# Loading x on two DMA queues instead of one

## The chip, the cores and the metric

The kernel runs on all 8 cores of one Trainium2 chip, one image of the batch on each. The cores exchange nothing. A run's time is the device time of the slowest core, in microseconds (us). Each core has TensorE (PE in the profile), VectorE (DVE), ScalarE (ACT), GpSimd (POOL) and SyncE (SP); SP computes nothing and issues DMAs. SP and ACT each issue DMAs on a queue of their own, which the profile calls q1 (SP) and q10 (ACT), and 16 DMA engines carry both.

## The reference

x is 8 x 128 x 128 x 256 in float32, so a core gets 128 x 128 positions ("tokens") of 256 channels, 16 MB. Two layers follow each other, each with a group normalisation (32 groups) and a residual:

```
x = x + L0(_gn(x))      # channel attention: s = p q over all tokens (256x256), softmax, product with q
x = x + L1(_gn(x))      # covariance of a 48x48 crop, Newton-Schulz root, mean, two 256x256 layers -> sigmoid gate * x
```

What bears on this case: the first layer needs the Gram matrix of all 16384 tokens (256x256) and the channel sums before anything else can be computed, so no later work starts until all of x has been loaded and multiplied. Statistics, softmax, crop, root and gate are then a long chain on small matrices, and at the end each token is multiplied by one 256x256 matrix and stored.

## The kernel before

x stays in SBUF for the whole program, in the tile `xs`: 128 partitions (rows h), 128 columns w, 256 channels. The first stage runs over 32 groups of four columns (`AG = 4`), in the order `GROUP_ORDER`. They are loaded by 19 DMAs (`LOADS`, line 39): loads 0 to 3 bring one group each (512 KB), loads 4 to 16 two groups each (1024 KB; load 4 has groups 4 and 5, load 8 has groups 12 and 13), and loads 17 and 18 one group each. SP issues all of them in order at the program's head (lines 291 and 292), each with a semaphore of its own, `x_in[i]`. After load 7 it also issues three small DMAs: `b1c` and `b2c`, which gather 256 single floats each, and `gam`, one float spread over 128 partitions. When the loads are issued, SP waits for groups 20 to 27 and turns them by DMA (line 304), then loads the two weights and goes on to turns and stores.

Each group passes three engines. ACT waits for the group's load and casts it to float16, the high half (line 401, a copy of line 371); DVE subtracts it from x to get the low half (line 550), and for the odd groups from 1 to 23 also adds x to a running sum (line 555); PE multiplies the halves into the Gram matrix (lines 895 and 896, four pairs of matmuls in a group), and for the other groups forms the channel sums as well (line 888, four matmuls). A ring of four slots (`HL = 4`) holds the halves, so ACT and DVE may run at most four groups ahead of PE, except in groups 20 to 27, which have slots of their own. Before the first group PE runs 24 matmuls on constants (line 882). After group 31 comes `e["gram"]`, on which ACT copies G0 to `e0` (line 405) and the chain starts.

At the program's end ACT issues 13 stores (lines 472 and 476) on its queue, beside those of SP (line 320).

Of the kernel before, what the change touches and what calls it, by code (L numbers as in the profile page):

```python
# [37 lines left out]
ALONE = (0, 1, 2, 3, GROUPS - 2, GROUPS - 1)  # L38
LOADS = [(GROUP_ORDER[g] * AG, AG if g in ALONE else CT) for g in range(GROUPS) if g in ALONE or g % 2 == 0]
LOAD_OF = [sum(i in ALONE or i % 2 == 0 for i in range(g + 1)) - 1 for g in range(GROUPS)]  # L40
KEPT = range(GROUPS - HL - KEEP, GROUPS - HL)

RING_PAIRS = [GROUP_ORDER[g] * (AG // 2) + i for g in range(GROUPS - HL, GROUPS) for i in range(AG // 2)]
# [86 lines left out]
def build(nc, x, gamma, w1, b1, w2, b2, out):  # L130
    x_rows = x.rearrange("b h w c -> (b h) w c")
# [4 lines left out]
    with ctx:  # L136
        def sb(name, shape, dt=f32):
            return ctx.enter_context(nc.sbuf_tensor(name, shape, dt))

        def sem(name):  # L140
            return ctx.enter_context(nc.semaphore(name))


        xs = sb("xs", [P, NT, C])
# [73 lines left out]
        x_in = [sem(f"x_in{i}") for i in range(len(LOADS))]  # L218
# [54 lines left out]
        def half_of(g):  # L273

            return keep[:, g - KEPT[0]] if g in KEPT else hl[:, g % HL]

        def ring_before(g):

            return g - HL - KEEP if g >= KEPT[-1] else g - HL

# [4 lines left out]
        def group_x(g):  # L285
            t0 = GROUP_ORDER[g] * AG
            return xs[:, t0:t0 + AG, :]

        @block.sync
        def _(sp):  # L290
            for i, (t0, n) in enumerate(LOADS):
                sp.dma_start(xs[:, t0:t0 + n, :], x_rows[:, t0:t0 + n, :]).then_inc(x_in[i], 16)
                if i == 7:
                    sp.dma_start(b1c[:, :], b1.rearrange("(k p) -> p k", p=P),
                                 allow_slow_non_contiguous=True).then_inc(small_in, 16)
                    sp.dma_start(b2c[:, :], b2.rearrange("(k p) -> p k", p=P),
                                 allow_slow_non_contiguous=True).then_inc(small_in, 16)
                    sp.dma_start(gam[:, :], gamma.rearrange("(a n) -> a n", a=1).broadcast_to([P, 1])).then_inc(small_in, 16)
            for gr in KEPT:
                t0 = GROUP_ORDER[gr] * AG  # L300
                sp.wait_ge(l_done, gr + 1)
                if gr in DVE_SUMS:
                    sp.wait_ge(accd_done, DVE_SUMS.index(gr) + 2)
                sp.dma_start_transpose(xs[:, t0:t0 + AG, :].bitcast(f16).rearrange("p t (b h) -> p (t b) h", h=P),
                                       half_of(gr).rearrange("p t c -> p (t c)")).then_inc(turned_kept, 16)
            sp.wait_ge(turned_kept, 16 * KEEP)
            sp.wait_ge(gram_read, KEPT[-1] + 1)
            sp.dma_start(w1c, tap1).then_inc(weights_in, 16)
            sp.dma_start(w2c, tap2).then_inc(weights_in, 16)
            for s in range(len(STAGED_PAIRS) // 2):  # L310
                t0 = 2 * STAGED_PAIRS[2 * s]
                sp.wait_ge(sl_done, 2 * s + 2)
                sp.dma_start_transpose(xs[:, t0:t0 + AG, :].bitcast(f16).rearrange("p t (b h) -> p (t b) h", h=P),
                                       stage[:, s % STAGES].rearrange("p q t c -> p (q t c)")).then_inc(turned[s % STAGES], 16)
            done = 0
            for n in LATE_STORES:
                done += n
                sp.wait_ge(late_done, done)
                t0 = 2 * LATE_PAIRS[done - n]
                sp.dma_start(out_rows[:, t0:t0 + 2 * n, :], xs[:, t0:t0 + 2 * n, :]).then_inc(stored_late, 16)  # L320
            sp.wait_ge(stored_late, 16 * len(LATE_STORES))
            sp.wait_ge(stored_early, 16 * (EARLY // 2))
# [47 lines left out]
        def _(act):  # L370
# [23 lines left out]
            fill = filling(R=r_step, T=t_step, E=e_step, S=s_step)  # L394


            for gr in range(GROUPS):
                act.wait_ge(x_in[LOAD_OF[gr]], 16)
                if gr >= HL and gr not in KEPT:
                    act.wait_ge(gram_read, ring_before(gr) + 1)  # L400
                copy(half_of(gr)[:, :, 0:C], group_x(gr)).then_inc(h_done, 1)
# [19 lines left out]
            for i, (u, m) in enumerate(CROPMM):  # L421
                row, rows = UNITS[u]
                n, c_0, cn = rows * CROP, row * CROP // NJ, rows * CROP // NJ
# [45 lines left out]
            for i in range(0, POOL_EARLY, 2):  # L469
                act.wait_ge(shifted_pool, i + 2)  # L470
                t0 = 2 * EARLY_PAIRS[i]
                act.dma_start(out_rows[:, t0:t0 + 4, :], xs[:, t0:t0 + 4, :]).then_inc(stored_early, 16)
                if i < DVE_EARLY:
                    act.wait_ge(shifted_dve, i + 2)
                    t0 = 2 * EARLY_PAIRS[POOL_EARLY + i]
# [3 lines left out]
        def _(dve):  # L479
# [65 lines left out]
            for gr in range(GROUPS):  # L545
                x_g = group_x(gr)
                dve.wait_ge(h_done, gr + 1)
                if gr >= HL and gr not in KEPT:
                    dve.wait_ge(gram_read, ring_before(gr) + 1)
                tt(half_of(gr)[:, :, C:2 * C], x_g, half_of(gr)[:, :, 0:C], ALU.subtract).then_inc(l_done, 1)  # L550
                if gr in DVE_SUMS:
                    dve.wait_ge(x_in[LOAD_OF[gr]], 16)
                    dve.wait_ge(accd_done, DVE_SUMS.index(gr) + 1)
# [237 lines left out]
        def _(pe):  # L791
            mm = nc.tensor.matmul

            def free_bank(n):

                before = BANK_BEFORE[n]
                if before is not None:
                    _, kind, i = ALL_STEPS[before]
                    pe.wait_ge(dict(R=r_copied, T=lT_done, E=early_done)[kind], i + 1)
# [260 lines left out]
```

## Time and profile before

| | us |
|---|---|
| median of 3 runs (226.5 to 246.05) | 229.54 |
| the profiled execution | 227.06 |
| its span on the slowest core, core 3 | 225.1 |
| spans of the other cores | 220.5 to 224.3 |

The span is the time from the first to the last instruction of one core; the profiled execution's own time is 2.0 us longer, which lies around it. In the profile's lines "line engine op out<-in" names the source line, the engine, and the tiles written and read; the bracket or last column has the idle time before it and what ended that. An engine's name with a q (SPq, ACTq) is its sequencer, which issues DMAs; the duration there is how long the issue took, not the transfer. PE is busy for 89% of the span, DVE for 74%, ACT for 45%, but these are means over stages with different limits.

### The profile page before, as it was taken

Reading aid. Unit: us, or ns where it says so; the run is one execution under the profiler, and the core shown is the slowest. Engines: PE = TensorE matmul, PEld = TensorE weight load, DVE = VectorE, ACT = ScalarE, POOL = GpSimd, SP = SyncE. Lnnn points to the kernel's source line nnn. Section 1 sums busy time; section 2 is a strip of 40 time slices with the busy share of each in tenths; the row PEclk is TensorE's granted clock in tenths of the full one; section 3 lists DMA queues with packets and bytes.
Section 4 is the critical chain, followed back from the end, with each engine's and each line's share of the span. In section 5 each row is a group of like instructions: output and inputs, shape, how many; then the busy total and the mean of one; then the engine's idle time right before and its main releaser. Section 6 shows DMA issues by size and latency. Waiting matters only on the chain.

```text
span 225.1 us, 3692 instructions; the slowest of 8 cores (220.5 to 225.1 us)
## 1 busy us (share of the span) xinstructions
PE 201.1 (89%) x1468; PEld 141.9 (63%) x1468; DVE 166.3 (74%) x299; ACT 102.4 (45%) x153; POOL 41.4 (18%) x48
## 2 busy tenths in 40 slices
PE   2778969999999869987999199999999999999991
PEld 2334423444445757523759078899998888888881
DVE  4579959999922988798917956666667999995451
ACT  4345536756702594699909457778652000000000
POOL 2000000000000101100000101000007999996000
PEclk9999996999999999999999769999999999999999
DMA  7999599999999940000040699999996999999995
GB/s 175 272 314 333 209 316 325 346 330 298 208 206 191 188 120 3 0 1 0 3 93 0 125 180 210 208 204 154 225 166 124 371 337 343 336 347 340 352 361 205
DMA packets 62817, 47.95 MB, mean 213 GB/s; under 512 B 55632, under 2 KB 56144, under 8 KB 61136
## 3 DMA queue, kind: packets, MB, share of 16 engines
q1 hardware_dynamic: 60928, 40.90, 72.9%
q10 hardware_dynamic: 1872, 6.82, 8.7%
q8 instruction: 11, 0.18, 0.3%
q14 instruction: 6, 0.05, 0.1%
HBM read 17.30 MB, written 16.78 MB: 151 GB/s over the span
## 4 chain that ended last, share of the span: by engine, by line
PE 51%; DVE 8%; ACT 5%; issue 1%; DVEq 0%
PE TP L824 15%; PE G L824 8%; PE ROW L824 6%; PE X L824 4%; PE G L841 4%; PE MAT L824 4%; ACT parts L371 2%; DVE kept L498 2%; PE COL L849 2%; PE X L841 2%; ACT kept L429 2%; PE G L957 2%; PE G L958 1%; DVE parts L660 1%; PE ROW L855 1%; DVE kept L658 1%
## 5 line engine op out<-in xcount | busy, mean ns | idle before, releaser
L895 PE MATMUL G<-parts 128*128 128x512 f16 x96 | 37.7, 393 | 1.5 <-DVE parts L550 1.5
L371 ACT ACTIVATE parts<-xs 128x1024 f16<-128x1024 f32 x24 | 24.5, 1052 | 22.4 <-DMA xs<-in_x 19.8
L550 DVE TENSOR_TENSOR parts<-xs,parts 128x1024 f16<-128x1024 f32 x24 | 28.4, 1219 | 7.8 <-ACT parts L371 7.8
L896 PE MATMUL G<-parts 128*128 128x384 f16 x96 | 32.1, 335 | 0.0
L371 ACT ACTIVATE kept<-xs 128x512 f16<-128x512 f32 (+1 forms) x44 | 28.4, 701 | 7.2 <-DMA xs<-kept 3.6
L498 DVE TENSOR_TENSOR kept<-xs,kept 128x512 f16<-128x512 f32 x36 | 23.0, 687 | 4.4 <-ACT kept L371 3.8
L365 POOL TENSOR_TENSOR xs<-xs,kept 128x512 f32<-128x512 f32 x14 | 17.8, 1271 | 29.6 <-ACT xs L371 29.6
L824 PE MATMUL TP<-wsp,xs 128*128 128x256 f16 x180 | 21.8, 272 | 0.0
L895 PEld LDWEIGHTS G<-parts 128*128 128x128 f16 x96 | 9.6, 100 | 15.6 <-issue 4.6
L824 PEld LDWEIGHTS TP<-wsp,xs 128*128 128x128 f16 x180 | 17.6, 99 | 2.6
L824 PE MATMUL G<-wf,xs 128*128 128x256 f16 x156 | 18.2, 273 | 0.0
L367 POOL TENSOR_TENSOR xs<-xs,kept 128x512 f32<-128x512 f32 x14 | 17.8, 1271 | 1.1
L371 ACT ACTIVATE xs<-TP 128x512 f32<-128x512 f32 (+2 forms) x21 | 13.7, 680 | 8.8 <-PE TP L824 5.8
L824 PE MATMUL TP<-wf,xs 128*128 128x256 f16 x144 | 16.7, 273 | 0.0
L824 PEld LDWEIGHTS G<-wf,xs 128*128 128x128 f16 x156 | 15.3, 98 | 1.8
L824 PEld LDWEIGHTS TP<-wf,xs 128*128 128x128 f16 x144 | 14.1, 98 | 1.6
L555 DVE TENSOR_TENSOR accd<-accd,xs 128x1024 f32<-128x1024 f32 x12 | 14.6, 1217 | 0.0
L345 POOL TENSOR_TENSOR r0col<-vecol,nhalf 128x2 f32<-128x2 f32 x1 | 0.7, 711 | 74.4 <-DVE vecol L507 74.4
L896 PEld LDWEIGHTS G<-parts 128*128 128x128 f16 x96 | 9.6, 100 | 5.7 <-issue 0.7
L895 PE MATMUL G<-kept 128*128 128x512 f16 x32 | 12.2, 381 | 0.0
L660 DVE TENSOR_TENSOR parts<-kept,parts 128x432 f16<-128x432 f32 (+1 forms) x12 | 10.1, 845 | 2.0 <-ACT parts L371 1.9
L787 DVE TENSOR_TENSOR xs<-G,kept 128x512 f32<-128x512 f32 x13 | 9.0, 692 | 3.3 <-PE G L824 3.1
(241 smaller groups left out, 342.3 us busy)
## 6 DMA issues: line engine op xcount, KB each, us to landing
xs<-in_x SPq DMA_DIRECT2D x13, 1024.0 KB, 22.6
out<-xs SPq DMA_DIRECT2D x18, 512.0 KB, 7.8
out<-xs ACTq DMA_DIRECT2D x13, 512.0 KB, 8.5
xs<-in_x SPq DMA_DIRECT2D x6, 512.0 KB, 8.7
kept<-in_L_conv_w SPq DMA_DIRECT2D x2, 256.0 KB, 3.6
out<-xs SPq DMA_DIRECT2D x2, 256.0 KB, 3.4
xs<-kept SPq DMA_TRANSPOSE x26, 5.1
b1c<-in_L_conv_b SPq DMA_DIRECT2D x1, 1.0 KB, 20.3
```

Of the source, the lines that this page charges most:

```text
L365: g.tensor_tensor(dst, dst, both_rows(alpha), ALU.mult).then_inc(scaled_pool, 1)
L367: g.tensor_tensor(dst, dst, both_rows(beta), ALU.add).then_inc(shifted_pool, 1)
L371: copy = lambda o, i: nc.scalar.activation(o, i, ACT.Copy)
L498: tt(staged(i)[:, :, C:2 * C], xs[:, t0:t0 + 2, :], staged(i)[:, :, 0:C], ALU.subtract).then_inc(sl_done, 1)
L550: tt(half_of(gr)[:, :, C:2 * C], x_g, half_of(gr)[:, :, 0:C], ALU.subtract).then_inc(l_done, 1)
L555: tt(acc, acc, x_g, ALU.add).then_inc(accd_done, 1)
L660: tt(ghl[:, m, :, 1, c_0:c_0 + cn], g.rearrange("p c j -> p j c"), ghl[:, m, :, 0, c_0:c_0 + cn], ALU.subtract).then_inc(gl_done, 1)
L787: tt(xs[:, 2 * q:2 * q + 2, :], obanks[i % OBANKS][:, :].rearrange("p (t c) -> p t c", t=2), both_rows(beta), ALU.add).then_inc(late_done, 1)
L824: last = mm(ps[:, t * C:(t + 1) * C], part(k, a)[:, 2 * q + t, :], w[:, k, b, :], start=(j == 0), stop=(j + 1 == len(terms)))
L841: last = [mm(ps[m], lhs[:, k, m * P:(m + 1) * P], rhs[:, k, :], start=(k == 0), stop=(k == KB - 1)) for m in range(KB)]
L895: mm(G0[:, :], h[:, 0:P], h, **io)
L896: last = mm(G1[:, 0:3 * P], h[:, P:C], h[:, P:2 * C], **io)
```

## The change

ACT issues every second load (1, 3, 5, ..., 17, nine of them) on its own queue, ahead of its first group; SP issues the other ten. Nothing else is changed: sizes, destinations, semaphores and the order in which groups are used stay.

```diff
--- before.py
+++ after.py
@@ -38,6 +38,7 @@
 LOAD_OF = [sum(i in ALONE or i % 2 == 0 for i in range(g + 1)) - 1 for g in range(GROUPS)]
+ACT_LOADS = range(1, len(LOADS), 2)
 KEPT = range(GROUPS - HL - KEEP, GROUPS - HL)
@@ -289,7 +290,8 @@
             for i, (t0, n) in enumerate(LOADS):
-                sp.dma_start(xs[:, t0:t0 + n, :], x_rows[:, t0:t0 + n, :]).then_inc(x_in[i], 16)
+                if i not in ACT_LOADS:
+                    sp.dma_start(xs[:, t0:t0 + n, :], x_rows[:, t0:t0 + n, :]).then_inc(x_in[i], 16)
                 if i == 7:
                     sp.dma_start(b1c[:, :], b1.rearrange("(k p) -> p k", p=P),
@@ -394,6 +396,9 @@
             fill = filling(R=r_step, T=t_step, E=e_step, S=s_step)
 
 
+            for i in ACT_LOADS:
+                t0, n = LOADS[i]
+                act.dma_start(xs[:, t0:t0 + n, :], x_rows[:, t0:t0 + n, :]).then_inc(x_in[i], 16)
             for gr in range(GROUPS):
                 act.wait_ge(x_in[LOAD_OF[gr]], 16)
```

SP at the program's head, before the change. `128x1024` is a load of one group, `128x2048` of two; the rows are in issue order.

```order
L292 DMA xs<-in_x 128x1024 x4
L292 DMA xs<-in_x 128x2048 x4
L294 DMA b1c<-in_L_conv_b 128x2x1
L296 DMA b2c<-in_L_conv_b 128x2x1
L298 DMA gam<-in_L_conv_gamma 128x1
L292 DMA xs<-in_x 128x2048 x9
L292 DMA xs<-in_x 128x1024 x2
L304 DMA_TRANSPOSE xs<-kept 128x16x128 x8
```

The same place of SP with the change.

```order
L294 DMA xs<-in_x 128x1024 x2
L294 DMA xs<-in_x 128x2048 x2
L296 DMA b1c<-in_L_conv_b 128x2x1
L298 DMA b2c<-in_L_conv_b 128x2x1
L300 DMA gam<-in_L_conv_gamma 128x1
L294 DMA xs<-in_x 128x2048 x5
L294 DMA xs<-in_x 128x1024
L306 DMA_TRANSPOSE xs<-kept 128x16x128 x8
```

Four loads (0, 2, 4, 6) now stand ahead of the three small DMAs in SP's queue, and behind them load 8 and five others; before, eight stood ahead of them.

ACT at the program's head, before the change.

```order
L371 UNCONDITIONAL_BRANCH
L371 ACT_TABLE_LOAD
L371 ACTIVATE parts<-xs 128x4x256 x20
L371 ACTIVATE kept<-xs 128x4x256 x8
L371 ACTIVATE parts<-xs 128x4x256 x4
```

The same place of ACT with the change.

```order
L371 UNCONDITIONAL_BRANCH
L401 DMA xs<-in_x 128x1024 x2
L401 DMA xs<-in_x 128x2048 x6
L401 DMA xs<-in_x 128x1024
L373 ACT_TABLE_LOAD
L373 ACTIVATE parts<-xs 128x4x256 x20
L373 ACTIVATE kept<-xs 128x4x256 x8
L373 ACTIVATE parts<-xs 128x4x256 x4
```

Nine DMA issues stand ahead of ACT's table load and of its first group.

## Rows read from the trace of the kernel before

**Rows 1.** Spans of the cores, and their mean granted TensorE clock.

```profile
core 1: 222.1 us, clock 0.992
...
core 3: 225.1 us, clock 0.977
```

**Rows 2.** Timeline of ACT, core 3: start us, us, what, [idle before <-releaser].

```profile
4.49 1.06 ACT L371 ACTIVATE parts<-xs 128x1024 f16<-128x1024 f32 x1 [2.39 <-DMA xs<-in_x]
8.12 1.06 ACT L371 ACTIVATE parts<-xs 128x1024 f16<-128x1024 f32 x1 [2.58 <-DMA xs<-in_x]
...
15.17 2.00 ACT L371 ACTIVATE parts<-xs 128x1024 f16<-128x1024 f32 x2 [2.22 <-DMA xs<-in_x]
18.22 2.00 ACT L371 ACTIVATE parts<-xs 128x1024 f16<-128x1024 f32 x2 [1.04 <-DMA xs<-in_x]
...
24.27 2.01 ACT L371 ACTIVATE parts<-xs 128x1024 f16<-128x1024 f32 x2 [0.81 <-DMA xs<-in_x]
31.21 2.00 ACT L371 ACTIVATE parts<-xs 128x1024 f16<-128x1024 f32 x2 [4.94 <-DMA xs<-in_x]
33.71 2.00 ACT L371 ACTIVATE parts<-xs 128x1024 f16<-128x1024 f32 x2 [0.49 <-DMA xs<-in_x]
...
38.90 1.06 ACT L371 ACTIVATE parts<-xs 128x1024 f16<-128x1024 f32 x1 [1.05 <-PE G L896]
...
42.36 1.06 ACT L371 ACTIVATE parts<-xs 128x1024 f16<-128x1024 f32 x1 [0.46 <-PE G L896]
43.65 2.00 ACT L371 ACTIVATE kept<-xs 128x1024 f16<-128x1024 f32 x2 [0.23 <-DMA xs<-in_x]
46.49 2.00 ACT L371 ACTIVATE kept<-xs 128x1024 f16<-128x1024 f32 x2 [0.83 <-DMA xs<-in_x]
...
71.75 0.60 ACT L371 ACTIVATE e<-G 128x512 f32<-128x512 f32 x1 [1.01 <-PE G L896]
```

**Rows 3.** DMA packets of core 3: from 15 to 19 us, then from 22 to 26 us.

```profile
DMA packets 177, 1.31 MB, mean 328 GB/s; under 512 B 17, under 2 KB 17, under 8 KB 17
...
DMA packets 695, 0.46 MB, mean 115 GB/s; under 512 B 639, under 2 KB 639, under 8 KB 639
```

**Rows 4.** Stretches of core 3: length, busy (instructions) by engine, PEclk, DMA, GB/s.

```profile
28.00:31.50 3.50, 3.47 (x21) 1.52 (x20) 1.98 (x2) 0.28 (x1) 0.00 (x0) 1.00 0.98 314
31.50:33.50 2.00, 0.00 (x0) 0.00 (x0) 1.20 (x2) 1.72 (x2) 0.00 (x0) 1.00 0.99 315
33.50:38.00 4.50, 4.42 (x17) 1.83 (x18) 4.50 (x6) 3.06 (x3) 0.00 (x0) 0.62 0.99 324
38.00:42.00 4.00, 4.00 (x25) 1.78 (x22) 4.00 (x5) 2.12 (x2) 0.00 (x0) 1.00 1.00 338
```

**Rows 5.** Timeline of ACT, core 1: group 12, and the copy after the Gram matrix.

```profile
30.65 2.00 ACT L371 ACTIVATE parts<-xs 128x1024 f16<-128x1024 f32 x2 [4.35 <-DMA xs<-in_x]
...
69.50 0.60 ACT L371 ACTIVATE e<-G 128x512 f32<-128x512 f32 x1 [1.01 <-PE G L896]
```

**Rows 6.** Timeline of SP's issues, core 3, and one of them alone.

```profile
0.81 3.96 SPq L292 DMA_DIRECT2D xs<-in_x  x8
4.82 0.76 SPq L294 DMA_DIRECT2D b1c<-in_L_conv_b  x1
5.62 1.05 SPq L296 DMA_DIRECT2D b2c<-in_L_conv_b  x1
6.72 1.83 SPq L298 DMA_DIRECT2D gam<-in_L_conv_gamma  x1
8.59 22.61 SPq L292 DMA_DIRECT2D xs<-in_x  x11
...
8.59 3.39 SPq L292 DMA_DIRECT2D xs<-in_x  x1
```

**Rows 7.** The first instruction of ACT on core 3, timeline.

```profile
0.81 1.28 ACT L371 ACT_TABLE_LOAD   x1 [0.81 <-PEq L1046]
```

**Rows 8.** The page's DMA queues and issues: queue, packets, MB; what, count, size, us to landing.

```profile
q10 hardware_dynamic: 1872, 6.82, 8.7%
...
out<-xs ACTq DMA_DIRECT2D x13, 512.0 KB, 8.5
...
b1c<-in_L_conv_b SPq DMA_DIRECT2D x1, 1.0 KB, 20.3
```

**Rows 9.** DMA queues of core 3 from 193 to 200 us: packets, MB, share.

```profile
q1 hardware_dynamic: 340, 1.23, 53.0%
q10 hardware_dynamic: 307, 1.13, 48.6%
```

**Rows 10.** Later places of core 3: the chain of waits, SP's turns, PE's first crop product.

```profile
81.11 1.29 ACT V L413 x4
...
47.18 30.92 SPq L304 DMA_TRANSPOSE xs<-kept  x8
...
88.76 1.44 PE L929 MATMUL X<-xs,wsp 128*128 128x432 f16 x6
```

## The prediction

> **What bounds the kernel now.** I read the spans of the cores first (core 3 is the slowest, 225.1 us [rows 1]; the profiled execution took 227.06, 2.48 under the median of 229.54 and 0.56 over the lowest run), then the first stage alone, since the change touches only loads, then what waits for it.
>
> The timeline of ACT shows when each load of the first stage lands, because ACT waits for it each time [rows 2]: one-group loads from 4.49 us on, load 4 at 15.17, load 5 at 18.22, load 7 at 24.27. Then comes one long gap: load 8 (groups 12 and 13) lands only at 31.21, 6.94 us after load 7. The four steps from there to load 12 at 43.65 take 12.44 us, 3.11 each. So 3.83 us are lost between loads 7 and 8, and the DMA packets say to what [rows 3]: at 15 to 19 us, 177 packets move 1.31 MB; at 22 to 26 us, 695 packets, 639 of them under 512 B, move 0.46 MB. These are `b1c`, `b2c` and `gam`, which stand in the queue between load 7 and load 8.
>
> PE follows: it has nothing to do from 31.5 to 33.5 us, and then works at a mean granted clock of 0.62 until 38, a fall from the 2.4 GHz level to 1.2 GHz for part of that stretch [rows 4]. After that it is busy without a break, and ACT waits for PE's ring (38.90, 42.36; two groups in 3.46 us) [rows 2]. From group 12 on nothing but this work sets the end of the stage: from ACT's start on group 12 to the copy of the finished Gram matrix it takes 71.75 - 31.21 = 40.54 us on core 3 [rows 2], and 69.50 - 30.65 = 38.85 us on core 1 [rows 5]. The 1.69 between them I put down to the clock. All later work waits for the Gram matrix, so a microsecond there is a microsecond of the whole, on every core.
>
> **The issues.** ACT's nine issues: SP's first eight took 3.96 us, 0.50 each [rows 6], so nine take 4.5 and end at 5.3; the table load of 1.28 [rows 7] then ends at 6.6. In SP's queue an issue can block: load 8's took 3.39 us, as did its successors about as long as a landing [rows 6]. That happens when much is outstanding. Count what a DMA puts on each of the 16 engines: 13 stores of ACT made 1872 packets [rows 8], 144 each, that is 128 rows and 16 semaphore writes, 9 for an engine; a load of 128 rows counts 9 as well. `b1c` and `b2c` have 256 floats, 17 for an engine, `gam` 128, so 9: 43 together. SP had four loads and these three outstanding (79) when load 8 made it wait. ACT's nine loads are 81, in a queue of its own: most should go in without a wait, and load 0 or 1, which share the bandwidth now, will have landed by about 8.1 [rows 2], after 6.6. Cost of the issues: nothing, covered by that wait. If the cover went (issues at twice the price, 9 us), the first group would start 2.6 us late, which the stall below covers in turn.
>
> **The order of arrival**, the term that counts. Both queues have work from 0.8 us on. When they compete, they share evenly: among the stores, from 193 to 200 us, SP's queue had 340 packets and ACT's 307 [rows 9]. The packet records under these sums, read one by one, change queue after every single packet wherever an engine has work from both. I take this for the loads: one packet from each in turn, whatever its size.
>
> - Loads 0 to 7 advance in pairs and are all there at about 24.3, as now. Load 4 comes with load 5 at 18.2, 3.05 later than 15.17 [rows 2].
> - Now SP's queue has 43 small packets for each engine, 4 bytes each, and then load 8. ACT's has loads 9, 11, 13, 15, 17: five times 9 = 45. One small packet for one 8 KB row: **while the 43 small ones pass, 43 of ACT's 45 pass**, and load 8 has not begun. It then has the engines nearly alone.
> - So load 8 lands when loads 0 to 7 (6 MB), ACT's other five (4.5 MB) and itself (1 MB) are in: 11.5 MB. Before, 11 MB were in at 43.65 (load 12) and 12 MB at 46.49 [rows 2]; halfway is 45.07.
> - The 3.83 us that the small packets cost may be hidden now, since large ones run between them, or not at all. I take half, 1.9: load 8 at 43.2. Bounds: 41.2 and 45.1.
>
> ACT's start on group 12 moves from 31.21 to 43.2, **12.0 us**. PE has run out of work well before: by the pair of 3.46 us [rows 2], groups 4 to 11, which start 3.05 later than now, end some 3 us later than 31.5, about 34.5. It then idles for ten microseconds and starts again at the lower clock. That fall is in core 3's 40.54 already; I take the same for a longer idle stretch, with 2 us more or 1.7 less as bounds. Loads 10, 12, 14, 16 and 18 follow from SP's queue alone at 3.11 each, and loads 9 to 17 of ACT are there by then. No later stall follows: a load of SP's is wanted only every second pair, 6.9 us apart, and comes 3.1 us after the last.
>
> What else moves: SP turns groups 20 to 27 (47.18, held 30.92 us, to 78.1), needed at 88.76 by the crop [rows 10]; group 27 is now ready about 12 us later but so is the crop. `b1c`, `b2c` and `gam` land near 39 and have their first reader after 81.11 [rows 10]. Both cost nothing.
>
> **Sum:** 227.06 + 12.0 (load 8) + 0 (issues) + 0 (turns) = **239.0 us**, 4% over the median and 5% over the profiled execution. The small packets at their two bounds give 237.1 and 241.0, with the clock's 235.4 to 243.
>
> The Trainium skill's page "DMA: Bandwidth & Descriptors", section "Queues, rings and completion order", says that an engine goes round the queues but takes a whole packet of typically 9 to 17 descriptors before it changes. The rows on the stores do not show turns that long; the rival of long turns says what they would do here.
>
> **Rivals.**
>
> 1. Long turns. If an engine serves a whole DMA's share from one queue before it changes, the three small DMAs cost three turns, not 43: loads 9, 11 and 13 pass, then load 8 (and perhaps load 15 before it). It lands at 10 to 11 MB; 11 MB is 43.65, 10 MB is 3.11 less, 40.5 [rows 2], less the 1.9: 38.6 to 41.8. That is 7.4 to 10.6 us late, 234.5 to 237.7. For it: the small DMAs gather single floats, and the stores I judged by have no such ones.
> 2. No starving. If small packets cost the SP queue no turn, loads 8 and 9 share what comes after 24.3 and land together at 33.71 less the 3.83 or part of it, 29.9 to 33.7. The group pairs from 4 on run without a gap from 18.2: four pairs of 3.46 reach 32.0. So group 12 starts between 32.0 and 33.7, 0.8 to 2.5 later than 31.21; without PE's idle stretch the 1.69 of the clock are saved: -0.9 to +2.5, **226 to 229.6 us**, not slower. It decides if load 8 lands by 33.7. For it: the even shares [rows 9] were of equal packets, and by bytes a 4-byte one is nothing. The Trainium skill's same page, section "Issuing engines are not separate DMA queues", says that a second issuing engine only saves the time to issue, which would leave the time as it was.
> 3. ACT held. If the space that blocked SP is shared between queues, ACT issues its last load only when most of the first eight are in, near 20 us, and starts group 0 there. Sixteen pairs at 3.46 and the two steps ahead of PE make 20 + 55.4 + 2.4 = 77.8 at least, against 71.75: +6 or more alone, and within 239 if load 8 is late as well. Against it: 81 packets for an engine are about what SP had outstanding before it waited.
> 4. Faster. With rival 2, and loads 0 and 1 not slowed by each other, group 4 starts at 15.17 as now and the idle 2 us and the 1.69 go: 223.4. Against it: a pair that shares the engines must end together.
>
> **How the numbers follow.** Turns of one packet with the stall: 0.66, 239. Rival 1: 0.12. Rival 3 alone: 0.05. Rival 2: 0.14. Rival 4: 0.03. The range 234 to 243 takes the first three (0.83, less the edges): 0.8. A measurement of this kernel tells about 2% from no change. Slower by over 2%: 0.83; within 2%: 0.14; faster: 0.03.
>
> **What would show it.** In the profile after: nine ACTq issues of about 0.5 us from 0.8 on; ACT's start on group 12 at 41 to 45 us with some 10 us of idle time before it that a DMA ended; ACT's starts on the two groups of load 9 right behind, without a wait; the small DMAs landing near 39; ACT's queue empty by then; PE idle from about 35 to 46 and at the lower clock after. Group 12 at 32 to 34 would be rival 2, at 38.6 to 41.8 rival 1; an issue of ACT of several microseconds and a first group after 10 us, rival 3. The prediction fails if the engines do not take turns by packet.

## The result, and the profile after

| | before | after |
|---|---|---|
| median, us | 228.02 (4 runs, 226.32 to 246.05) | 245.15 (4 runs, 243.06 to 263.52) |
| the profiled execution | 227.06 | 244.86 |
| its span on the slowest core | 225.1, core 3 | 242.6, core 2 |

The change makes the kernel **slower by 7.5%**: a ratio of 1.0747, with a 95% interval of 1.0585 to 1.091. (Some executions of every kernel, 246.05 and 263.52 us among these, take many microseconds longer, with a lower granted clock on the cores of one die or both; all ratios here leave them out.) Forecast were 239.0 us, range 234 to 243. The direction came as forecast, and so did the way in which load 8 is starved; the size did not: 17.8 us between the profiled executions instead of 12.0, and the median lies above the range.

The timeline of ACT on core 2, the slowest (start us, us, what, [idle before <-releaser]), answers [rows 2]:

```profile
0.82 6.55 ACTq L401 DMA_DIRECT2D xs<-in_x  x9
7.40 1.28 ACT L373 ACT_TABLE_LOAD   x1 [7.40 <-issue]
8.69 2.00 ACT L373 ACTIVATE parts<-xs 128x1024 f16<-128x1024 f32 x2
11.60 2.10 ACT L373 ACTIVATE parts<-xs 128x1024 f16<-128x1024 f32 x2 [0.91 <-DMA xs<-in_x]
18.10 3.90 ACT L373 ACTIVATE parts<-xs 128x1024 f16<-128x1024 f32 x4 [4.41 <-DMA xs<-in_x]
24.80 3.90 ACT L373 ACTIVATE parts<-xs 128x1024 f16<-128x1024 f32 x4 [2.81 <-DMA xs<-in_x]
44.38 3.90 ACT L373 ACTIVATE parts<-xs 128x1024 f16<-128x1024 f32 x4 [15.68 <-DMA xs<-in_x]
...
85.89 0.60 ACT L373 ACTIVATE e<-G 128x512 f32<-128x512 f32 x1 [1.01 <-PE G L901]
```

Loads now arrive in pairs, at 11.6 (loads 2 and 3), 18.1 and 24.8. Where load 8 came 6.94 us after load 7, it comes 19.58 after loads 6 and 7: at 44.38 instead of 31.21 us. ACT stands idle for 15.68 us before it. The row of four activations behind it has no wait inside: load 9, ACT's, had long been there.

DMA packets of core 2 in three stretches show what passed meanwhile (packets; then by queue: packets, MB, share of 16 engines; q1 is SP's, q10 ACT's). From 12 to 20 us:

```profile
q10 hardware_dynamic: 180, 1.33, 50.9%
q1 hardware_dynamic: 181, 1.35, 47.9%
```

From 24 to 36 us:

```profile
DMA packets 1089, 3.96 MB, mean 330 GB/s; under 512 B 602, under 2 KB 602, under 8 KB 613
...
q10 hardware_dynamic: 544, 3.94, 93.3%
q1 hardware_dynamic: 544, 0.00, 2.5%
```

From 40 to 44 us:

```profile
q1 hardware_dynamic: 171, 1.28, 95.9%
q10 hardware_dynamic: 7, 0.01, 0.6%
```

These are the lines to learn from. From 24 to 36 us the two queues had exactly the same number of packets, 544, and ACT's moved 3.94 MB with them and SP's none. The bytes come at 330 GB/s; before, 22 to 26 us had 115 [rows 3]. But they are those of loads that nobody waits for yet. The records under these sums, taken one by one in the order of their starts, show it closer: on core 7 from 25.5 to 38 us, over 1,056 packets, SP's count is never more than 2 ahead of ACT's or 1 behind; on core 2 the two differ by 10 at most, over 16 engines. (The records name the queue of a packet, not its engine.) From 40 us on ACT's queue is empty and load 8 comes alone.

Stretches of core 2 answer [rows 4] (length, busy by engine PE, PEld, DVE, ACT, POOL, then PEclk, DMA share, GB/s):

```profile
28.00:34.50 6.50, 6.39 (x36) 2.91 (x34) 4.90 (x5) 0.70 (x1) 0.00 (x0) 1.00 0.93 318
34.50:47.00 12.50, 0.25 (x4) 0.11 (x4) 1.53 (x2) 2.62 (x3) 0.00 (x0) 0.66 0.99 328
47.00:53.00 6.00, 6.00 (x24) 2.29 (x20) 6.00 (x6) 2.34 (x3) 0.00 (x0) 0.56 0.99 342
53.00:57.00 4.00, 4.00 (x26) 1.80 (x23) 3.38 (x4) 2.62 (x3) 0.00 (x0) 1.00 0.48 182
```

PE runs dry at 34.5 us, idles for over twelve microseconds, restarts with a mean granted clock of 0.56 (most of that stretch at 1.2 GHz, the lower of its two levels), and is back at 2.4 GHz by 53.

**Where the 17.8 us are.** Core 2 after against core 3 before: load 8 lands 44.38 - 31.21 = 13.2 later. From there to the copy of the Gram matrix it takes 85.89 - 44.38 = 41.51, against 40.54 [rows 2]: 1.0. From that copy to the end of the span, 242.6 - 85.9 = 156.7 against 225.1 - 71.75 = 153.35: 3.4. Around the span, 2.3 against 2.0: 0.3. Together 17.9, by rounding.

Core 2 is only one way to reach this time. Core 7 has a span of 241.1, and this is its timeline of ACT:

```profile
48.17 3.90 ACT L373 ACTIVATE parts<-xs 128x1024 f16<-128x1024 f32 x4 [19.20 <-DMA xs<-in_x]
...
89.33 0.60 ACT L373 ACTIVATE e<-G 128x512 f32<-128x512 f32 x1 [1.01 <-PE G L901]
```

Load 8 is 3.8 us later than on core 2, and the rest takes 151.8 us instead of 156.7. Over the eight cores load 8 lands at 42.6 to 48.2 us, and the spans are 234.8 to 242.6.

### The profile page after: what moved, and what is told of

It reads as the page before. It is cut to its first block, busy times and chain, and to the rows that moved or that the text cites. A ratio compares the mean times of both kernels' runs of the same rounds, so it can differ in the third digit from the quotient of the medians.

```text
span 242.6 us, 3692 instructions; the slowest of 8 cores (234.8 to 242.6 us)
## 1 busy us (share of the span) xinstructions
PE 205.5 (85%) x1468; PEld 143.5 (59%) x1468; DVE 166.0 (68%) x299; ACT 101.1 (42%) x153; POOL 41.4 (17%) x48
## 3 DMA queue, kind: packets, MB, share of 16 engines
q10 hardware_dynamic: 3168, 14.68, 18.1%
## 4 chain that ended last, share of the span: by engine, by line
PE 44%; DVE 9%; ACT 5%; DMA 3%; issue 1%; DVEq 0%
PE TP L829 13%; PE G L829 7%; PE ROW L829 5%; PE X L829 4%; PE G L846 4%; PE MAT L829 3%; DMA xs<-kept 3%; DVE kept L503 3%; ACT parts L373 2%; PE X L846 2%; ACT kept L434 2%; PE G L962 2%; PE G L963 1%; DVE parts L665 1%; PE ROW L860 1%; PE COL L854 1%
## 5 line engine op out<-in xcount | busy, mean ns | idle before, releaser
L900 PE MATMUL G<-parts 128*128 128x512 f16 x96 | 39.3, 410 | 0.0
L373 ACT ACTIVATE parts<-xs 128x1024 f16<-128x1024 f32 x24 | 23.9, 1047 | 28.9 <-DMA xs<-in_x 23.8
L901 PE MATMUL G<-parts 128*128 128x384 f16 x96 | 33.4, 348 | 0.0
L367 POOL TENSOR_TENSOR xs<-xs,kept 128x512 f32<-128x512 f32 x14 | 17.8, 1273 | 32.8 <-ACT xs L373 32.8
L829 PE MATMUL TP<-wsp,xs 128*128 128x256 f16 x180 | 22.8, 280 | 0.0
L893 PE MATMUL ROW<-parts,ones 128*32 128x512 f16 x56 | 6.0, 421 | 17.3 <-DVE parts L555 17.3
L829 PEld LDWEIGHTS TP<-wsp,xs 128*128 128x128 f16 x180 | 18.2, 102 | 3.3
L900 PEld LDWEIGHTS G<-parts 128*128 128x128 f16 x96 | 10.0, 104 | 15.0 <-issue 6.6
L369 POOL TENSOR_TENSOR xs<-xs,kept 128x512 f32<-128x512 f32 x14 | 17.8, 1271 | 1.1
L829 PE MATMUL TP<-wf,xs 128*128 128x256 f16 x144 | 16.7, 273 | 0.0
L893 PEld LDWEIGHTS ROW<-parts,ones 128*32 128x32 f16 x56 | 1.5, 94 | 22.6 <-DVE parts L555 19.6
L560 DVE TENSOR_TENSOR accd<-accd,xs 128x1024 f32<-128x1024 f32 x12 | 14.6, 1217 | 0.0
L901 PEld LDWEIGHTS G<-parts 128*128 128x128 f16 x96 | 10.0, 104 | 6.3 <-issue 1.7
```

What stands on the lines that cost most here:

```text
L367: g.tensor_tensor(dst, dst, both_rows(alpha), ALU.mult).then_inc(scaled_pool, 1)
L369: g.tensor_tensor(dst, dst, both_rows(beta), ALU.add).then_inc(shifted_pool, 1)
L373: copy = lambda o, i: nc.scalar.activation(o, i, ACT.Copy)
L560: tt(acc, acc, x_g, ALU.add).then_inc(accd_done, 1)
L829: last = mm(ps[:, t * C:(t + 1) * C], part(k, a)[:, 2 * q + t, :], w[:, k, b, :], start=(j == 0), stop=(j + 1 == len(terms)))
L893: last = mm(ROW[QUADRANT * t:QUADRANT * (t + 1), :], ones16[:, :], half_of(gr)[:, t, :], start=(gr == PE_SUMS[0]), stop=(gr == PE_SUMS[-1]))
```

## The experiments

Nine runs follow; one of them (e7) is the change itself again. **Theory A:** the engines of DMA take one packet from each queue in turn, so the 43 small packets of an engine let 43 of ACT's large ones go first, and load 8 is starved. **Theory B:** they take a DMA's whole share in turn, as rival 1 had it. **Theory C:** something else in having two queues costs the time: a slower start, worse bandwidth, contention. What has to be explained beside it is why the loss is 17 us and not 12.

### Two queues, small DMAs last (e1)

```diff
             for i, (t0, n) in enumerate(LOADS):
                 if i not in ACT_LOADS:
                     sp.dma_start(xs[:, t0:t0 + n, :], ...)
-                if i == 7:
-                    sp.dma_start(b1c ...); sp.dma_start(b2c ...); sp.dma_start(gam ...)
+            sp.dma_start(b1c ...); sp.dma_start(b2c ...); sp.dma_start(gam ...)
```

> The change, with the three small DMAs issued by SP behind its last load instead of behind load 6. Starving by packet turns (my theory): nothing stands between load 6 and load 8 in SP's queue, so loads 8 and 9 land together at about 31 us, ACT starts group 12 at 31 to 32 instead of at 43 to 48, and the time falls from 245 to about 227 (226 to 229). Rival, the second queue itself costs (nine issues and a table load ahead of ACT's first group, pairs that land together): the time stays at 240 or more and group 12 still starts late.

Measured: 228.43 us, 1.0083 times the kernel before (1.0028 to 1.0137). Timeline of ACT, core 0, and DMA queues of core 0 from 24 to 28 us:

```profile
31.62 3.90 ACT L372 ACTIVATE parts<-xs 128x1024 f16<-128x1024 f32 x4 [3.25 <-DMA xs<-in_x]
```

```profile
q10 hardware_dynamic: 90, 0.70, 50.9%
q1 hardware_dynamic: 88, 0.72, 49.8%
```

With the three small DMAs out of the way the queues share packets and bytes alike, group 12 starts at 29.5 to 31.6 us over the cores, and nearly the whole loss is gone: 245.15 - 228.43 = 16.7 us, or a ratio of 1.0083 in place of 1.0747. Theory C is left with 0.8% at most: in the profile of e1 cores 0, 3 and 4 have a fall of the clock near 82 us, and the slowest core is one of them.

### One queue, small DMAs last (e2)

The same move in the kernel before.

> The kernel before on one queue, with the three small DMAs behind the last load. If they cost 1.1 to 3.8 us of loading between loads 7 and 8, load 8 lands near 27.5 on every core, PE has no idle time at group 12 and its clock does not fall there: 222 to 225 us against 227, faster by 1 to 2%. If the gap there has another cause, nothing changes. Compared with the two-queue kernel with small DMAs last it shows what the second queue alone costs: by the landing of loads in pairs 3 us at group 4, so 2 to 4 us.

Measured: 224.09 to 226.51 us, ratio 0.996 (0.9913 to 1.0007). Timeline of ACT, core 6:

```profile
14.61 2.01 ACT L370 ACTIVATE parts<-xs 128x1024 f16<-128x1024 f32 x2 [2.11 <-DMA xs<-in_x]
...
27.66 2.01 ACT L370 ACTIVATE parts<-xs 128x1024 f16<-128x1024 f32 x2 [1.57 <-DMA xs<-in_x]
```

Group 12 starts at 27.4 to 28.6 us on all cores instead of 28.9 to 31.2, but of these 1.5 to 2.6 us only 0.4% shows, which cannot be told from nothing. The expectation, 222 to 225 us, missed. A part of the reason is seen in the profiled execution: on its slowest core, and on that one alone, the clock falls at 79 us, just ahead of the crop, and the stage from the exponential to the crop's products takes 9.2 us instead of 7.6; it gives back 1.6. Whether other executions do the same is not shown. Against e1 (0.996 and 1.0083) it shows what two queues cost by themselves, 1.2% or some 3 us. Loads 4 and 5 share the engines, and load 4 is there at 16.8 to 17.9 us over the cores of e1 instead of 14.6 to 15.4; loads 8 and 9 share them too, and group 12 starts some 2 to 3 us later. This is core 4 of e1:

```profile
17.75 3.90 ACT L372 ACTIVATE parts<-xs 128x1024 f16<-128x1024 f32 x4 [4.60 <-DMA xs<-in_x]
```

### One queue, the loads in the order in which two queues deliver them (e3)

```diff
+ARRIVAL = [*range(8), *range(9, 19, 2), *range(8, 19, 2)]
-            for i, (t0, n) in enumerate(LOADS):
+            for i in ARRIVAL:
+                t0, n = LOADS[i]
                 sp.dma_start(xs[:, t0:t0 + n, :], ...)
-                if i == 7:
+                if i == 17:
```

> One queue, SP's alone, but the loads are issued in the order in which the two queues brought them: 0 to 7, then 9, 11, 13, 15, 17, the three small DMAs, then 8, 10, 12, 14, 16, 18. ACT issues nothing. If only the order of arrival costs, load 8 lands at 45 to 48 us and the time is that of the change, 242 to 247. If ACT's issues or the sharing of two queues cost anything beyond the order, this is faster by that amount; by the rival that the order is harmless it is 227 to 230.

Measured: 241.97, 242.22 and 244.25 us, ratio 1.0722 (1.0598 to 1.0846). Timeline of ACT, core 2:

```profile
44.70 3.90 ACT L373 ACTIVATE parts<-xs 128x1024 f16<-128x1024 f32 x4 [18.79 <-DMA xs<-in_x]
```

The kernel has one queue, and loses what the change loses as far as these three executions tell, with load 8 at 41.6 to 46.4 us over the cores. So the order of arrival is enough for nearly all of the loss: a second queue, ACT's issues and a late start need not be called on, and what e1 leaves to them, up to 0.8%, is within the interval here. It tells also that the scatter of load 8 does not need two queues.

### Only `b1c` ahead of load 8 (e4)

`b1c` stays where it is; `b2c` and `gam` go behind the last load. An engine then has 17 small packets there instead of 43, in one DMA instead of three.

> The change, with only b1c left between load 6 and load 8, and b2c and gam behind the last load: 17 small packets for each engine instead of 43. Turns of one packet: 17 packets of ACT pass, two loads but one packet, then load 8 shares with the rest, and it lands when 9.9 MB are in, 37.5 to 39.5 us; the time is about 234 to 237. Turns of a whole DMA's share: one turn, load 9, and load 8 lands at 8 to 9 MB, 32 to 35.5 us, 228 to 231. If the number of small packets does not matter: as the change, 245.

Measured: 233.88 us, ratio 1.0338 (1.0255 to 1.0421), group 12 at 35.3 to 37.1 us. Timeline of ACT, core 6, then DMA queues of core 6 from 24 to 28 us:

```profile
35.96 3.90 ACT L373 ACTIVATE parts<-xs 128x1024 f16<-128x1024 f32 x4 [7.82 <-DMA xs<-in_x]
```

```profile
q10 hardware_dynamic: 180, 1.34, 95.9%
q1 hardware_dynamic: 182, 0.00, 2.6%
```

This decides between A and B. By B one small DMA costs one turn, so load 9 goes first and load 8 is there soon behind it. That is two loads' time, 24.3 + 2 x 3.11 = 30.5, or three, 33.6, if another of ACT's shares the engines with it. By A 17 of ACT's packets pass on each engine, which is 1.9 loads, and then load 8 takes turns with one more load of ACT's: 3.9 loads' time, 24.3 + 3.9 x 3.11 = 36.4 us. It was 35.3 to 37.1. The small packets took little here (1.34 MB in 4 us are 335 GB/s), which fits with load 8 and the time both a little before what was expected. Equal turns of a few packets, nine and nine, would let 18 pass and so give the same landing; they are ruled out by the counts that stay within 2 of each other after the change, not by e4 or e8.

### More small packets than ACT has large ones (e8)

`b1` and `b2` are fetched twice, the second time into spare tiles: 77 small packets for an engine between loads 6 and 8, while ACT's queue has 45 large ones.

```diff
+                    for pad, b in ((pad1, b1), (pad2, b2)):
+                        sp.dma_start(pad[:, :], b.rearrange("(k p) -> p k", p=P), ...).then_inc(pad_in, 16)
```

> The change with b1 and b2 gathered a second time between load 6 and load 8, into tiles that nobody reads: 77 small packets for each engine instead of 43, against ACT's 45. Turns of one packet: ACT's queue is empty after 45, and the other 32 pass alone, which costs what they cost on one queue, 26 to 88 ns each: load 8 lands 1 to 3 us later than in the change, and the time is 246 to 249. If the delay grew with the number of small packets (13 us for 43), load 8 would land 10 us later, 255. If only the number of DMAs counted (five turns, not three), ACT's last load would pass too, and nothing more.

Measured: 242.54 us, ratio 1.0733 (1.0675 to 1.079), group 12 at 42.2 to 45.7 us. The loss no longer grows, though 34 more were added than the change has: once ACT's queue is empty nothing is left to be let through, and small packets without a rival go by quickly. The extra microseconds expected for them did not come. So the number that decides is the smaller of the two: 17 of 45 gave 3.4%, 43 of 45 gives 7.5%, 77 of 45 gives 7.3%.

### The small DMAs one load further on (e9)

`if i == 7:` becomes `if i == 9:`, so they stand behind load 8 and ahead of load 10.

> The change, with the three small DMAs one load later in SP's queue: behind load 8, ahead of load 10. Turns of one packet: load 8 is in time again (31 us, with load 9), and load 10 starves in its place. ACT has loads 11, 13, 15 and 17 left, 36 packets for an engine, so all of them pass, and load 10 lands when 8 + 3.5 + 1 = 12.5 MB are in, 24.3 + 6.5 x 3.11 = 44.5 us, up to 48 on a core whose slowest engines lag as in the change. ACT starts group 16 there instead of at 37; DVE and PE, which run 2.5 us behind, wait 6 to 9 us: 233 to 237 us. If it is load 8 or the place in the first stage that matters, not what stands behind the small ones, the time is 245 or 228.

Measured: 237.73 us, just over the 233 to 237 expected, ratio 1.0479 (1.0391 to 1.0567). Timeline of ACT, core 5:

```profile
29.84 3.11 ACT L373 ACTIVATE parts<-xs 128x1024 f16<-128x1024 f32 x3 [2.31 <-PE G L901]
...
48.42 3.90 ACT L373 ACTIVATE parts<-xs 128x1024 f16<-128x1024 f32 x4 [13.96 <-DMA xs<-in_x]
```

Load 8 is in time again (29.7 to 31.5 us over the cores) and load 10 takes its place as the late one, at 44.4 to 48.4. The stall moves with the small DMAs. It costs less here because PE has the four groups of loads 8 and 9 to work on meanwhile.

### The change once more (e7)

> The change itself once more, for a second profile. In the first, the stage from the first vector product to the last gate took 23 us on cores 2 and 3 and 19.8 to 20.7 on the other six, and core 2 was the slowest of all for it. If the change causes that, two or more cores show it again; if it is chance of the turns there, other cores or none do. Load 8 at 42 to 48 us again, the span 240 to 243.

Measured: 244.11 us. Timeline of ACT on its slowest core, 6, span 241.9:

```profile
0.82 6.75 ACTq L401 DMA_DIRECT2D xs<-in_x  x9
...
48.16 3.90 ACT L373 ACTIVATE parts<-xs 128x1024 f16<-128x1024 f32 x4 [19.92 <-DMA xs<-in_x]
...
89.76 0.60 ACT L373 ACTIVATE e<-G 128x512 f32<-128x512 f32 x1 [1.01 <-PE G L901]
```

The same time, and another composition. Against core 3 before: load 8 is 16.95 us later, the stretch to the Gram matrix 1.06 longer, the rest 1.2 shorter. The 3.4 us that core 2 lost behind the Gram matrix do not come back on any core here. In the first profile cores 2 and 3 took 23.0 and 23.1 us from the first vector product to the last gate and the six others 19.8 to 20.7; here all eight take 19.8 to 20.7. So that loss came in one of two profiles and is no fixed part of the change; what repeats is that **some core gets load 8 at 48 us**, or nearly.

### The small DMAs on ACT's queue, first (e5) and late (e6)

Both put all loads back on SP and let ACT issue the three small DMAs: e5 ahead of its first group, e6 behind its last group of the first stage.

```diff
 (e6)
+            act.dma_start(b1c ...); act.dma_start(b2c ...); act.dma_start(gam ...)
             act.wait_ge(e["psum_done"], 1)
```

> The reverse of the change: SP issues all 19 loads as before, and ACT issues only the three small DMAs, at its head. Turns of one packet: the small ones take every second turn but next to no time beside large ones, so no load is late and the gap between loads 7 and 8 is gone: load 8 lands near 27.5, PE does not run dry at group 12, and nothing is added in front of SP's turns; 222 to 225 us, 1 to 2% faster than before. If small packets cost time wherever they stand (80 ns each), the first loads land 1 to 3 us later and the time is as before. If two queues in themselves cost, it is slower than before.

Measured (e5): two executions can be compared, 228.02 and 227.64 us, beside 224.66 to 227.73 for the kernel before. That is no comparison with an interval, but it is not the gain that was expected. Timeline of ACT, core 2:

```profile
13.92 1.06 ACT L365 ACTIVATE parts<-xs 128x1024 f16<-128x1024 f32 x1 [3.67 <-DMA xs<-in_x]
15.38 1.06 ACT L365 ACTIVATE parts<-xs 128x1024 f16<-128x1024 f32 x1 [0.40 <-DMA xs<-in_x]
...
31.46 2.00 ACT L365 ACTIVATE parts<-xs 128x1024 f16<-128x1024 f32 x2 [2.09 <-DMA xs<-in_x]
```

Groups 2 and 3 start at 13.92 and 15.38 us, where core 3 before has 9.39 and 11.90. Beside the first loads the small packets do delay: load 4 is there at 18.06 on this core, not 15.17, and at 16.1 to 18.1 over the cores instead of 15.0 to 15.8. So small packets cost time beside large ones too, against the "next to no time" of the expectation. Load 8, at 28.7 to 32.0 us over the cores, is about where it was before.

> SP issues all 19 loads as before; ACT issues the three small DMAs after its last group of the first stage, near 60 us, when nothing but SP's turns uses the DMA engines and their first reader is 20 us away. Loads as with the small DMAs last on SP's queue (load 8 near 28), but nothing ahead of SP's turns, so no wait for the turned groups at the crop: 222 to 225 us. If they disturb the turns, one to three us more at the crop.

Measured (e6): 225.47 us, again just over what was expected, ratio 0.9953 (0.9915 to 0.9991). Timelines of ACTq and ACT, core 6:

```profile
28.88 2.00 ACT L365 ACTIVATE parts<-xs 128x1024 f16<-128x1024 f32 x2 [2.28 <-DMA xs<-in_x]
...
55.80 0.44 ACTq L396 DMA_DIRECT2D b1c<-in_L_conv_b  x1
...
68.18 0.60 ACT L365 ACTIVATE e<-G 128x512 f32<-128x512 f32 x1 [1.01 <-PE G L895]
```

This is half a per cent below the kernel before and 8% below the change; from e2 (0.996) it cannot be told. Nothing small meets a load. The Gram matrix is copied at 67.3 to 69.2 us instead of up to 71.75. The profiled execution took 227.17 us, 1.7 above the median, and in it cores 3, 6 and 7 have a fall of the clock near 80 us, worth the same 1.6 us as in e2.

## Why the prediction was right in its mechanism and wrong in its size

- **The issues: forecast too cheap, at no cost in the end.** Nine issues took 6.55 us on core 2 and 5.2 to 7.1 over the cores, 0.58 to 0.79 each, not 0.50. A second queue at work explains little of it: in e2 SP's first nine took 5.0 to 5.8 us alone. The table load ended at 8.68, half a microsecond after load 0 would have been wanted at 8.2. The stall covered that, as the prediction's clause on a lost cover had it. None of ACT's issues took several microseconds, so rival 3 fell. (SP had 79 packets for an engine outstanding when load 8's issue went through at 11.98 us; when it began to wait, at 8.59, loads 2 and 3 were out as well, so 97.)
- **The order of arrival: right for the loads, on evidence that did not show it.** "One small packet for one 8 KB row: while the 43 small ones pass, 43 of ACT's 45 pass" is what 544 against 544 packets show, what e1 undoes, what e3 reproduces without a second queue, and what e4 and e8 scale. Rival 2 needed load 8 by 33.7 us; it landed at 42.6 at the earliest. For rival 1, the Trainium skill's page "DMA: Bandwidth & Descriptors", section "Queues, rings and completion order", says that an engine drains a whole packet of some 9 to 17 descriptors from one queue before it goes to the next; rival 1, a DMA's whole share in turn, put load 8 at 38.6 to 41.8 us in this kernel. The loads disagree: load 8 landed at 42.6 to 48.2, and two counts that stay within 2 packets of each other over 1,056 leave no room for turns of 9. The measurement decides. But the stores, from which the prediction took its turns of one packet, do not disagree with long turns. Their records are said there to "change queue after every single packet wherever an engine has work from both". On core 3 before, ACT issued stores at 185.55 and 186.38 us and SP one at 187.09, and the first packet of ACT's first store came 0.9 us after its issue (175.23, 176.10). Yet these are the DMA queues from 188.5 to 190.5 us:

```profile
q10 hardware_dynamic: 183, 0.68, 97.5%
q1 hardware_dynamic: 9, 0.03, 4.3%
```

One queue was served almost alone while the other had work, and then the other: from 192.0 to 193.5 us SP's had 138 packets and ACT's 4. The even sums of [rows 9] hide this. So turns of one packet were right for the loads by luck, as far as the stores were the ground for them; rival 1, at 0.12, had the better reading of the stores. Why loads change queue by single packets and these stores do not, no run tests.
- **When load 8 lands: the step that failed.** The prediction has "load 8 at 43.2. Bounds: 41.2 and 45.1". The mean over the cores is 44.9, the earliest 42.6, the latest 48.17 (48.16 in e7, on its slowest core). So the term of 12.0 us measured 13.2 on core 2, the slowest of the profile after, where 3.4 us behind the Gram matrix came on top, and 17.0 on core 7 and in e7. The prediction had taken one core's landings, core 3's, where the latest of eight can decide; and on the late cores two sizes in its sum were too small. One is the delivery. Counting the packets of 4 KB and more as they end, 11.5 MB are in at 43.2 us on core 3 before; less the 1.9 that is 41.3, and it came at 43.5 on core 7 and at 42.5 on core 6 of e7. The other is the distance from there to the landing, 1.9 in the forecast, 4.7 and 5.7 on these two. A load is there when its last engine is. In the records of the semaphore writes the sixteen shares of load 8 on core 7 land from 41.1 us on, and the last four at 46.0, 46.3, 47.5 and 48.1; on core 6 of e7, from 39.8, and the last four at 46.9, 47.2, 47.8 and 48.1. On core 3 before they are 27.6 to 31.2. So the distance from first to last grows from 3.6 to 7 and 8 us.
- **The small packets' own time: half on the mean, nearly all on the late cores.** The prediction took half of 3.83 us. DMA packets from 24 to 36 us on core 7, first after the change, then in e1, where no small ones are in the way:

```profile
DMA packets 971, 3.55 MB, mean 296 GB/s; under 512 B 539, under 2 KB 539, under 8 KB 539
...
DMA packets 561, 4.11 MB, mean 343 GB/s; under 512 B 60, under 2 KB 60, under 8 KB 60
```

Over the cores it is 296 to 330 GB/s after the change and 341 to 348 in e1, and the cores with 296 to 303 (1, 3, 5 and 7) are those with load 8 last. By the count above 11.5 MB are in 2.3 us later than in e1 on the mean, 1.5 in e7, and 3.3 later on core 7; in the kernel before they are 2.8 us later than in e2. So the small ones are not hidden between large ones.
- **PE and the clock: right.** "about 34.5" for the end of PE's work is what the stretches show; 41.51 and 41.60 us for group 12 to the Gram matrix are within the 40.54 + 2 of its bounds, 1.0 above the value taken.
- **Later loads: right.** ACT waited for x four times in the first 90 us (23.8 us in all, 15.7 the longest) and never behind group 12, as its waits on core 2 have it:

```profile
ACT parts L373 <- DMA xs<-in_x: 23.8, 4, 15.7
```

- **The small DMAs near 39: right.** `gam` was issued at 4.54 us and took 34.8 to land, so 39.3; nobody waits for it.
- **The 3.4 us behind the Gram matrix** on core 2 were in no step. e7 did not repeat them, and e7's time is the same because another core was late with load 8.

**What stays open.** Why a quarter of the engines falls behind on some cores, and not on others, was not settled. The records say where it happens. In e3 the shares of load 17, just ahead of the small DMAs, land 0.9 to 1.9 us apart, those of `b1c` and `b2c` 0.3 to 1.3, those of `gam` 1.2 to 3.8, and those of load 8, behind it, 2.5 to 6.3. After the change `gam` has 0.9 to 4.3 us and load 8 2.1 to 7.1, and the cores with the one wide have the other wide. In e4, with `b1c` alone ahead of it, load 8 has 1.5 to 2.2, and in e1 no load has more than 3.6 in the 55 us of the stage. So the long stretch of work does not do it by itself; in these records it comes with `gam`, the float spread over 128 partitions. What in `gam` does it is not shown: no run moves it alone, and in the kernel before it had 0.7 to 1.8 and load 8 behind it 2.5 to 3.8. Of each pair of neighbouring cores (0 and 1, 2 and 3, 4 and 5, 6 and 7) one is later than the other by 1.8 to 6.2 us in the profile after as in e7, and not always the same one. That speaks for something the two share, but no run tested it. In e3, with one queue, the scatter over the cores is there too (41.6 to 46.4).

## What to carry to other kernels

Before loads are split over two DMA queues, count packets in each, not bytes: here a gather of single floats ahead of a load cost that load as many of the other queue's packets as it had itself, up to all there were. Look for the turns in the records of the same kind of transfer: those of the stores were others. Keep such DMAs out of any queue that is in competition, behind the last load that anyone waits for (e1, e6). And when a wait is for "the load", forecast its slowest engine on the latest core: here that was 5 us behind the forecast made from bytes on one core.

## What the runs showed of the hardware

- Two queues of loads alternate by single packets even at 4 bytes against 8 KB: 544 to 544 in 12 us, 182 to 180 in 4 us of e4. Two queues of stores need not: 183 to 9 in 2 us on core 3 before, with work in both.
- Forty-three small packets per engine cost bandwidth alone in a queue (115 GB/s in place of 328 [rows 3]) and beside large ones (296 to 330 GB/s in place of 341 to 348 in e1), 1.5 to 2.8 us on the mean of the cores, yet 16.7 us in all where they stand ahead of a load and another queue has loads to send.
- Nine issues of loads took ACT 5.2 to 7.1 us beside SP's, and SP alone 5.0 to 5.8 in e2; the three small DMAs took ACT 0.44 to 0.50 us each at 55.80 us in e6.
- A load split over 16 engines can land on them 7 to 8 us apart, here behind a DMA that spreads one float over 128 partitions.
- Ending a stall 1.5 to 2.6 us earlier (e2) was worth 0.4%, within the noise, and 0.5% in e6. The profiles of e1, e2 and e6 have a fall of the clock near 80 us on three, one and three cores, worth some 1.6 us there; that of the kernel before has none at that place.
